# Second copy of the head output written by GpSimd, expert ranks by two all-pairs instructions, and two changes of order at the start and the end, in an attention and expert block on 8 cores

**Profiler page.** The page is one execution under the profiler, slowest core; times in us unless marked ns, Lnnn a source line. Parts: engine busy times, 40 slices in busy tenths (PEclk is TensorE's granted clock), DMA queues, the critical chain, the costliest instruction groups (busy, mean ns, idle before and its releaser), DMA issues.

```text
span 247.9 us, 4140 instructions; the slowest of 8 cores (239.1 to 247.9 us)
## 1 busy us (share of the span) xinstructions
PE 220.1 (89%) x1255; PEld 188.2 (76%) x1255; DVE 193.7 (78%) x410; ACT 172.8 (70%) x361; POOL 161.8 (65%) x218
## 2 busy tenths in 40 slices
PE   6298949999979998999999989999699988998854
PEld 6177738789868896889698969887588867897843
DVE  2978897989884988697878988698739797889443
ACT  2357939777976898778975997589557894897110
POOL 3729736697679948985799769967586648345000
PEclk9779968999999999999999999999799999999795
DMA  4539074644793199418933685267721894402011
GB/s 121 113 90 189 3 148 94 167 151 115 156 256 91 42 198 245 100 56 191 247 84 94 123 244 129 82 132 193 189 66 42 189 228 86 137 21 87 0 42 42
DMA packets 18517, 30.88 MB, mean 125 GB/s; under 512 B 2524, under 2 KB 7360, under 8 KB 18496
## 3 DMA queue, kind: packets, MB, share of 16 engines
q1 hardware_dynamic: 16064, 26.40, 45.1%
q10 hardware_dynamic: 2432, 4.23, 6.2%
HBM read 14.32 MB, written 0.31 MB: 59 GB/s over the span
## 4 chain that ended last, share of the span: by engine, by line
PE 38%; DVE 17%; POOL 11%; DMA 10%; issue 10%; ACT 7%; SPq 5%; ACTq 0%; POOLq 0%; DVEq 0%
PE ps L1027 12%; DMA o<-o 5%; PE ps L1007 5%; PE ps L994 5%; PE ps L948 4%; PE ps L950 4%; PE ps L949 4%; DVE pT_lo L781 3%; SPq L346 3%; DVE prb L770 3%; DVE hid_lo L756 2%; POOL k_lo L499 2%; DMA k_c<-k_hi 2%; ACT pT_hi L621 2%; DVE xn L735 2%
## 5 line engine op out<-in xcount | busy, mean ns | idle before, releaser
L770 DVE CUSTOM_DVE_ANT_0 prb<-ps,mask 128x1024 f32<-128x1024 f32 (+1 forms) x64 | 52.3, 818 | 22.0 <-PE ps L994 19.9
L621 ACT ACTIVATE pT_hi<-ps 128x256 fp32r<-128x256 f32 (+1 forms) x96 | 47.9, 516 | 25.4 <-PE ps L1007 25.0
L610 ACT ACTIVATE prb<-prb,nmax 128x1024 f32<-128x1024 f32 (+1 forms) x64 | 53.1, 829 | 14.9 <-DVE nmax L770 13.5
L781 DVE TENSOR_TENSOR pT_lo<-ps,pT_hi 128x256 fp32r<-128x256 f32 (+1 forms) x96 | 54.3, 593 | 10.0 <-ACT pT_hi L621 9.0
L1007 PE MATMUL ps<-ident,prb 128*128 128x128 f32 x320 | 48.0, 274 | 0.4 <-DVE pT_lo L781 0.4
L1007 PEld LDWEIGHTS ps<-ident,prb 128*128 128x128 f32 x320 | 38.5, 141 | 6.7 <-issue 0.8
L1027 PE MATMUL ps<-pT_hi,vv 128*128 128x256 f32 (+2 forms) x120 | 39.3, 343 | 0.0
L1027 PE MATMUL ps<-pT_lo,vv 128*128 128x256 f32 (+2 forms) x120 | 38.1, 339 | 0.0
L756 DVE SCALAR_TENSOR_TENSOR hid_lo<-h_st,rb,hid_hi 128x512 fp32r<-128x512 f32 x32 | 30.1, 947 | 0.0
L994 PE MATMUL ps<-k_hi,q_zd 128*128 128x256 f32 (+1 forms) x96 | 29.6, 362 | 0.7 <-DVE nmax L770 0.7
L994 PE MATMUL ps<-k_c,q_zd 128*128 128x256 f32 (+1 forms) x96 | 29.3, 360 | 0.0
(11 more groups left out here) (146 smaller groups left out, 487.5 us busy)
## 6 DMA issues: line engine op xcount, KB each, us to landing
w_raw<-w SPq DMA_DIRECT2D x16, 256.0 KB, 4.7
r_bc<-recip_rows ACTq DMA_DIRECT2D x16, 256.0 KB, 3.6
q_zd<-q_hi SPq DMA_DIRECT2D x15, 256.0 KB, 3.2
k_c<-k_lo SPq DMA_DIRECT2D x15, 256.0 KB, 4.9
k_c<-k_hi SPq DMA_DIRECT2D x15, 256.0 KB, 5.2
g_bc<-gate_rows SPq DMA_DIRECT2D x9, 256.0 KB, 4.4
q_zd<-q_lo SPq DMA_DIRECT2D x16, 128.0 KB, 3.2
o<-o SPq DMA_DIRECT2D x14, 128.0 KB, 3.5
```

The source lines that it names most:

```text
L610: nc.scalar.activation(v, v, ACT.Exp, bias=nmax[:, m], scale=-1.0, accum_out=rsum[:, head % 4, slot:slot + 1]).then_inc(exp_done, 1)
L621: nc.scalar.activation(pT_view(pT_hi[head % 2], unit, c), chunk_view(unit, c), ACT.Copy).then_inc(t_hi, 1)
L770: nc.vector.tensor_tensor_reduce(prb[slot_of(unit)][:, :], score_view(unit), mask[:, NK - n:NK], 1.0, MASKED, ALU.add, ALU.min, nmax[:, m] ...
L781: nc.vector.tensor_tensor(pT_view(pT_lo[head % 2], unit, c), chunk_view(unit, c), pT_view(pT_hi[head % 2], unit, c).bitcast(F32), ALU.subt ...
```

**Starting point.**

| what | value |
|---|---|
| median of 3 runs | 250.43 us (248.54, 255.19, 250.43) |
| profiled execution, span of the slowest core (core 3) | 247.9 us, TensorE clock 0.944 |
| spans of the eight cores | 239.1 to 247.9 us, clocks 0.972 to 0.944 |
| TensorE matmul, weight load | 220.1 us (89%), 188.2 us (76%) |
| VectorE | 193.7 us (78%) |
| ScalarE | 172.8 us (70%) |
| GpSimd | 161.8 us (65%) |

**Task.**

```python
xn = layernorm(x)
# attention: 16 heads of 64, causal, n = 1024 tokens, emb = 128
q, k, v = (xn @ w_q), (xn @ w_k), (xn @ w_v)        # each split into heads
att = softmax(where(causal, q k^T / 64, -inf))
attn = (att @ v) @ w_u + b_u
# experts: 8 of 128 -> 512 -> 128, the 2 most probable of each token
xn2 = layernorm(xn) * gamma + beta
probs = softmax(xn2 @ Wr + br)
scores, idx = top_k(probs, 2)
full = relu(xn2 @ W1[e] + b1[e]) @ W2[e] + b2[e]    # for every e
c = relu(b1) @ W2 + b2
ffn = xn + sum over the 2 of scores * (full[idx] - c[idx] + c.sum())
out = x + attn + ffn
```

**Change tried.** GpSimd writes the upper half of `o_2` itself, from `o_n`, between the high and the low part; the 14 DMA issues go. The ranks of the experts come from one subtraction over all pairs of experts and one comparison with a constant tile (zero or the smallest normal float32, for the ties), instead of 22 VectorE instructions in three steps; the softmax over the experts is moved ahead of the loop. GpSimd's memsets of `pT` and `csum` go ahead of its first splits, and `split_wv(0)` waits until VectorE has finished the statistics. The last head's reciprocals go into `csum`'s place once the product that reads it is through, one step earlier than before.

```diff
@@ -24,6 +24,7 @@
 HD = 64
 LN_EPS = 1e-5
 MASKED = 3.0e38
+TINY = float(np.finfo(np.float32).tiny)
 
 
 NX, FB = 8, 4
@@ -88,6 +89,7 @@
         res = prb[QB - 1][:, 0:NQ].rearrange("p (t e) -> p t e", e=P)
         nmax, rsum, rinv, r_st = sb("nmax", [P, 8]), sb("rsum", [P, 4, QB]), sb("rinv", [P, 4, QB]), sb("r_st", [P, 2, P])
         r_bc = sb("r_bc", [P, NQ])
+        r_last = csum[:, :, :].rearrange("p f h -> p (f h)")
 
         PT = 4 * 512 + 4 * 256
         pT_hi = [sb(f"pT_hi{i}", [P, PT], F32R) for i in range(2)]
@@ -115,6 +117,7 @@
         logit, prob, rank = (sb(n, [P, QB, NX], scope=setup) for n in ("logit", "prob", "rank"))
         r_stat = sb("r_stat", [P, 3, QB], scope=setup)
         beats = sb("beats", [P, QB, NX, NX], scope=setup)
+        tie = sb("tie", [P, NX, NX], scope=setup)
         gate = sb("gate", [P, NX + 1, QB], scope=setup)
         setup.close()
         vv = [vv0, sb("vv1", [P, KB, GH, P], F32R)]
...
@@ -354,10 +358,6 @@
                     sp.dma_start(k_c[0][his, keys].bitcast(F32), k_hi[0][mine, keys].bitcast(F32)).then_inc(qk_in[0], 16)
                 sp.wait_ge(qk_lo, 2)
                 sp.dma_start(q_zd[0][his, 1].bitcast(F32), q_lo[mine, :].bitcast(F32)).then_inc(qk_in[0], 16)
-
-            def dup_o(head):
-                sp.wait_ge(o_hi, head + 1)
-                sp.dma_start(o_2[HD:P, head % 2, :].bitcast(F32), o_1[0:HD, head % 2, :].bitcast(F32)).then_inc(o_dup, 16)
 
             load_wqk(0)
             sp.dma_start(par[:, :], params).then_inc(ld_par, 16)
@@ -383,7 +383,6 @@
                 if it:
                     load_wu(it)
                     load_gates(it + 1)
-                    dup_o(2 * it - 1)
                 if nxt:
                     load_w1(it + 1)
                 if it % 2 and it // 2 + 2 < GROUPS:
@@ -396,8 +395,6 @@
                     sp.wait_ge(gT_out, 16)
                     load_gates(0)
                     load_gates(1)
-                if nxt:
-                    dup_o(2 * it)
             sp.wait_ge(t_ready, chunk_no(UNITS - QB + 1))
             sp.dma_start(res[:, :, :], x_t[:, 0::2, :]).then_inc(ld_res, 16)
             out_t = out.rearrange("(t p) e -> p t e", p=P)
@@ -415,6 +412,11 @@
             pool.wait_ge(made, 2)
             nc.gpsimd.affine_select(out=ident[:, :], in_=ident[:, :], compare_op=ALU.not_equal, fill=1.0,
                                     base=0, pattern=[[-1, P]], channel_multiplier=1).then_inc(made, 1)
+
+            nc.gpsimd.memset(tie[:, :, :], 0.0).then_inc(tie_made, 1)
+            pool.wait_ge(tie_made, 1)
+            nc.gpsimd.affine_select(out=tie[:, :, :], in_=tie[:, :, :], compare_op=ALU.is_gt, fill=TINY,
+                                    base=0, pattern=[[1, NX], [-1, NX]], channel_multiplier=0).then_inc(tie_made, 1)
 
             def split_wqk(pair):
                 pool.wait_ge(ld_wqk, 16 * (pair + 1))
@@ -504,14 +506,13 @@
                     pool.wait_ge(out_ready, head // 2)
                 nc.gpsimd.tensor_scalar(o_1[:, head % 2, :], o_n[:, :], 1.0, 1.0, ALU.mult, ALU.mult).then_inc(o_hi, 1)
                 pool.wait_ge(o_hi, head + 1)
+                nc.gpsimd.tensor_scalar(o_2[HD:P, head % 2, :], o_n[0:HD, :], 1.0, 1.0, ALU.mult, ALU.mult).then_inc(o_dup, 1)
+                pool.wait_ge(o_dup, head + 1)
                 nc.gpsimd.tensor_tensor(o_2[0:HD, head % 2, :], o_n[0:HD, :], o_1[0:HD, head % 2, :].bitcast(F32), ALU.subtract
                                         ).then_inc(o_lo, 1)
 
             for h in range(2):
                 nc.gpsimd.memset(q_zd[h][:, 0, :].bitcast(F32), 0.0).then_inc(made, 1)
-            split_wqk(0)
-            split_wv(0)
-
             for t in (*pT_hi, *pT_lo):
                 nc.gpsimd.memset(t[:, 2048:PT].rearrange("p (k q) -> p k q", q=256)[:, 2:4, 0:P].bitcast(F32), 0.0
                                  ).then_inc(made, 1)
@@ -519,6 +520,9 @@
                 nc.gpsimd.memset(t[:, 0:2048].rearrange("p (k q) -> p k q", q=512)[:, 2:4, 0:P].bitcast(F32), 0.0
                                  ).then_inc(made, 1)
             nc.gpsimd.memset(csum[:, :, :], 0.0).then_inc(made, 1)
+            split_wqk(0)
+            pool.wait_ge(var_done, 3)
+            split_wv(0)
             split_wqk(1)
 
             mine = slice(0, HD)
@@ -644,6 +648,11 @@
                 if head:
                     act.wait_ge(o_norm, head)
                 nc.scalar.dma_start(r_bc[:, :], recip_rows[head:head + 1, :].to_broadcast([P, NQ])).then_inc(ld_r, 16)
+
+            def load_last_recip():
+                act.wait_ge(r_out, 16 * HEADS)
+                act.wait_ge(ct_ready, 1)
+                nc.scalar.dma_start(r_last, recip_rows[HEADS - 1:HEADS, :].to_broadcast([P, NQ])).then_inc(ld_r_last, 16)
 
             for n in range(3):
                 project_hi(n)
@@ -687,8 +696,10 @@
                             value_hi(n)
                         if kind == "h" and n not in put_off(it, u):
                             hidden_hi(n)
-                    if unit % QB == 3:
+                    if unit % QB == 3 and unit < UNITS - 1:
                         load_recip(unit // QB)
+                    if unit == UNITS - 2:
+                        load_last_recip()
 
             for half in HALVES:
                 last_pair_hi(HEADS - 1, half)
@@ -836,17 +847,14 @@
                 step(nc.vector.reciprocal(r_stat[:, 2, :], r_stat[:, 1, :]))
                 step(nc.vector.tensor_tensor(prob[:, :, :], prob[:, :, :], over_experts(2), ALU.mult))
 
-            def route_compare(experts):
-                for e in experts:
-                    mine = prob[:, :, e:e + 1]
-                    last = nc.vector.memset(beats[:, :, e, e], 0.0)
-                    if e > 0:
-                        last = nc.vector.tensor_tensor(beats[:, :, 0:e, e], mine.to_broadcast([P, QB, e]), prob[:, :, 0:e],
-                                                       ALU.is_gt)
-                    if e < NX - 1:
-                        last = nc.vector.tensor_tensor(beats[:, :, e + 1:NX, e], mine.to_broadcast([P, QB, NX - 1 - e]),
-                                                       prob[:, :, e + 1:NX], ALU.is_ge)
-                step(last)
+            def route_compare():
+
+                square = [P, QB, NX, NX]
+                dve.wait_ge(tie_made, 2)
+                step(nc.vector.tensor_tensor(beats[:, :, :, :], prob[:, :, :].unsqueeze(2).to_broadcast(square),
+                                             prob[:, :, :].unsqueeze(3).to_broadcast(square), ALU.subtract))
+                step(nc.vector.tensor_tensor(beats[:, :, :, :], beats[:, :, :, :],
+                                             tie[:, :, :].unsqueeze(1).to_broadcast(square), ALU.is_ge))
 
             def route_gates():
                 step(nc.vector.tensor_reduce(rank[:, :, :], beats[:, :, :, :], AX.X, ALU.add))
@@ -874,6 +882,7 @@
             row_max(1)
             value_lo(3)
             row_max(2)
+            route_softmax()
             project_lo(3)
             for it in range(PAIRS):
                 for u in range(STEPS):
@@ -884,16 +893,14 @@
                         row_max(unit + AHEAD)
                     if unit % QB == 1:
                         head_recip(unit // QB)
-                    if unit == 0:
-                        route_softmax()
                     for kind, n in late:
                         if kind == "v":
                             value_lo(n)
                     if u == 2 and it:
                         head_norm(2 * it - 1)
                     transposed_lo(unit)
-                    if it == 0 and u < 3:
-                        route_compare(((0, 1, 2), (3, 4, 5), (6, 7))[u])
+                    if it == 0 and u == 2:
+                        route_compare()
                     if it == 0 and u == 3:
                         route_gates()
                     if it == 0 and u == 6:
@@ -920,9 +927,9 @@
             for i, half in enumerate(HALVES):
                 dve.wait_ge(o_ready, HEADS + i)
                 if i == 0:
-                    dve.wait_ge(ld_r, 16 * HEADS)
+                    dve.wait_ge(ld_r_last, 16)
                     dve.wait_ge(o_lo, HEADS - 1)
-                nc.vector.tensor_tensor(o_n[:, half], ps[:, HALF_BANKS[i], half], r_bc[:, half], ALU.mult).then_inc(o_norm, 1)
+                nc.vector.tensor_tensor(o_n[:, half], ps[:, HALF_BANKS[i], half], r_last[:, half], ALU.mult).then_inc(o_norm, 1)
             for half in HALVES:
                 last_pair_lo(HEADS - 1, half)
             for i, half in enumerate(HALVES):
@@ -1031,7 +1038,7 @@
             def project_out(pair):
                 pe.wait_ge(wu_lo_done, wu_split(pair))
                 pe.wait_ge(o_lo, 2 * (pair + 1))
-                pe.wait_ge(o_dup, 32 * (pair + 1))
+                pe.wait_ge(o_dup, 2 * (pair + 1))
                 bank_is_read("out", pair)
                 for h in range(2):
```

(3 more changed lines are left out.)

**Outcome.** New time over old: 0.9604, so faster.

The changed kernel takes 240.11 us (median of 4 runs, 238.15 to 241.77) where the kernel before took 250.13 us (4 runs, 248.54 to 255.19): ratio 0.9604, 95% interval 0.9509 to 0.9700. On another chip, measured again in the experiments, the ratio was 0.9689 (0.9617 to 0.9761). The profiled execution of after took 238.15 us, its longest span is 236.4 us. Some runs are over 1.5% longer than the fastest of their kernel; ratios here leave them out and medians do not, so the two can differ.

What follows compares the result with a forecast made beforehand. It took three stretches as bound by different things: VectorE held up by GpSimd, then VectorE, TensorE's DMA waits, and the last reciprocals. 2.0 + 2.0 + 2.6 + 2.4 = 9.0 us off 250.43 gave 241.4, stated as 242.0, range 238.0 to 246.5.

Steps and rivals of the forecast that it cites:

- The start: Start of the kernel: GpSimd holds up VectorE's four normalisations (4.13 us); with its memsets moved, first projections come 2.0 us earlier.
- the 2.05 us of the 128x4 product: At the start: the product behind VectorE's four normalisations takes 2.05 us, read as VectorE held up by GpSimd.
- The expert ranks: Rank comparisons, in a stretch that VectorE bounds: two wide instructions and the earlier softmax should give 2.0 us.
- The copy: In the loop: TensorE's 5.0 us of waits for the DMA go, 1.4 and 1.0 us come back, 2.6 us left.
- other releasers: In the loop: other things TensorE waits for, ready a little short of the DMA, take back 1.0 us.
- The term for what comes back: In the loop: two further GpSimd instructions with semaphores take back 1.4 us, waits a little short of the DMA 1.0.
- The end: End of the kernel: VectorE idles 2.47 us for the last reciprocals; loading them early takes 2.4 us off the path.
- the slowest core's clock: Whole kernel: it and the loop's other waits may swallow some gain, so 242.0 us was said instead of 241.4.
- The fear: In the loop: GpSimd's 8.7 us delay its q and k splits, giving 249 us, no change; chance of within 2%: 0.16.

**Why the prediction was right, and where its terms were off.**

The forecast was 242.0 us, range 238.0 to 246.5, from 250.43; measured were 240.11 us, against 250.13 us before. Direction and size were right, and all four parts took away the wait that they were meant to. The main cause of the 10 us is not one part: it is four waits taken off the path, worth by stages about 1.4 us (GpSimd's memsets beside VectorE's first normalisations), 2.4 us (the ranks of the experts), 2.5 to 3.4 us (the second copy of the head output) and 2.2 us (the last head's reciprocals), with two of them, the copy and the ranks, also followed by half clock on some cores. The copy is the largest by this reckoning: moved to GpSimd alone, it made the kernel faster by 1.4% (ratio 0.9864, interval 0.9748 to 0.9981), 3.4 us of the 7.8 us that the whole change brought on the same chip (0.9689). The interval leaves it anywhere from 0.5 to 6.3 us, so that it is the largest is likely and not shown.

- The start (memsets moved out of the way of VectorE's normalisations), forecast 2.0 us. The first row maximum started 1.4 us earlier: 21.3 us, mean of the medians of three kernels with the memsets in their old place (21.9, 21.2, 20.8), against 19.9 for seven with them ahead (19.0 to 20.9). VectorE's four normalisations fell from 4.13 to 1.15 us on the slowest core. That core was the worst of eight: before, they took 1.7 to 4.1 us by core, and the median of the start of the last transpose behind them moved by only 0.9 us (10.8 to 9.9). The term was too large because a core's worst case was taken for all. Nor did the 2.05 us of the 128x4 product come on top, as it ran from 10.15 to 12.20 us, inside the 4.13 us.
- The expert ranks, forecast 2.0 us. The stage up to the gates is 17.5, 19.0 and 17.1 us in the three kernels with the 22 small instructions, 15.3 to 15.5 in the seven without: 2.4 us. Beyond what was forecast, TensorE waited there 1.2 to 3.5 us for VectorE's queue and waits 0.6 us now, and of the eleven cores that waited 2.3 us or more in these three kernels ten had a stretch at half clock there.
- The copy, forecast 2.6 us in the loop: 5.0 us of waits less 1.4 us for GpSimd's work and 1.0 us for other releasers. With the copy put back alone, the loop took 179.2 us against 175.8; with the copy alone changed, 174.5 against 177.0: 3.4 and 2.5 us. Between before and after it shrank by 1.2 us only. In both pairs of kernels the faster start goes with a longer loop, by 2.2 us with the copy by DMA (177.0 to 179.2) and by 1.3 us with it on GpSimd (174.5 to 175.8), so part of what the start gains seems to be lost again; each pair rests on one profile per kernel. The term for what comes back was too small: on average over the cores 4.2 us of waits for the copy went, and waits for the staged q and k and for the reciprocals' load rose from 0.5 to 2.9 us. With smaller ones, 3.4 us in all came back where 2.4 had been allowed for. These lengths are loose: with only the ranks put back the loop took 178.7 us though the copy was on GpSimd. The waits are not loose: 4.2 to 6.4 us per core for the copy in the three kernels with the DMA and none in the seven without, and for its two successors 0.1 to 0.5 against 2.9 to 5.0 us.
- The end (the last head's reciprocals loaded early), forecast 2.4 us. With the late load of the reciprocals put back alone, the stage up to the last product took 12.6 us against 10.4 and VectorE idled 2.14 us: 2.2 us. The stage gained 3.4 us between before and after. The other 1.2 us are a low-clock stretch that five cores of before had in it: 13.6 to 14.3 us on these, 12.1 to 12.4 on the other three.
- The step that was mis-stated is the clock. The prediction took the slowest core's clock as something that may swallow gain. It added gain: 0.962 to 0.993 in the mean over the cores (0.986 on another chip). In the stage at the end, the same work took 10.4 us at full clock and 11.9 or 12.0 us with 3.4 us of it at 1.2 GHz, so such a stretch cost 1.5 to 1.6 us. The Trainium skill, "TensorE: Matmul & The Clock Gate", section "What's actually happening", calls the low state the default that activity releases; the trace agrees, as with 20 idle products put ahead of the wait for the first copy the clock of that stretch stayed at 1.00 on all cores, where it had fallen on six. As a remedy this failed: the products took 4.70 us, a wait of up to 4.8 us came back one pair later, and the time was 250.1 us.
- The fear, GpSimd's 8.7 us eating the loop's gain and most of the start's, came true in small part. GpSimd grew from 11% to 30% of the chain of waits, and TensorE waits 1.4 us per core for staged q and k, 0.1 us before. Nor was it the DMA's traffic that cost: with the same 14 transfers issued and nobody waiting for them the kernel took 242.17 us, beside 242.07 us without them.

What the memsets, the ranks and the reciprocals are worth one by one in the whole can't be told: put back alone they gave 240.37, 241.87 and 243.52 us, ratios to before 0.974, 0.977 and 0.979 with intervals of about 0.015 to 0.025 in width, and the changed kernel itself was not run on that chip. Their order by stages is 1.4, 2.4 and 2.2 us, the first no larger than the spread between kernels that start alike. With the copy put back alone, too, the whole is loose: 242.79 to 253.55 us.

**What to carry to other kernels.**

A small on-chip copy that a bottleneck engine waits for does better as a short instruction on an engine with room (0.61 us) than as a DMA behind a queue of loads (6.8 us from issue to reader on one core), even where it lengthens an engine that the path touches. But look for the waits just behind it: here 3.4 us of others came for 4.2 us that went. Count what TensorE's clock does behind a wait, not the wait alone, and read it on every core, as the slowest core's rows overstate one cause and its neighbours show another. Keep GpSimd's bulk work out of the time in which VectorE does short, critical steps. Before filling a wait with idle products, measure how long they take.

**What was not expected of the hardware.**

- A wait of TensorE for a queue of VectorE came in steps of about 1.15 us by core (1.2, 2.3, 3.5), though all cores run the same program; GpSimd's instructions in that stretch are 1.26 to 1.30 us long, and single 128x20 and 128x28 products of VectorE took 1.28 and 0.85 us where others of their kind took 0.17. With two wide instructions the wait was 0.6 us on every core. On core 3 of before the slow 128x20 product begins and ends with one subtraction of GpSimd, so the steps are likely whole instructions of GpSimd that a small product of VectorE had to let pass; the delay of each product was not followed on every core:

```profile
31.99 1.26 POOL L471 TENSOR_TENSOR w_lo<-w_raw,w_hi 128x512 fp32r<-128x512 f32 x1
...
32.02 1.28 DVE L847 TENSOR_TENSOR beats<-prob 128x20 f32<-128x20 f32 x1
```

- The 6.8 us of the copy on core 0 of before: issued at 62.59 us, behind seven loads and copies, first read at 69.36 us. Its reader's four products then started 0.43 to 0.56 us apart, at a clock of 0.52, where 512 columns start 0.23 us apart at full clock.

```profile
69.36 0.77 PE L1037 MATMUL ps<-o,wu 128*128 128x512 f32 x1 [4.66 <-DMA o<-o]
69.92 0.63 PE L1038 MATMUL ps<-o,wu 128*128 128x512 f32 x1
70.35 0.63 PE L1037 MATMUL ps<-o,wu 128*128 128x512 f32 x1
70.78 0.63 PE L1038 MATMUL ps<-o,wu 128*128 128x512 f32 x1
```
